# Graph layer with residual norm: source rows of nine edge tiles fetched by SyncE instead of GpSimd

### What does this kernel compute?

```python
out_deg = jnp.maximum(jax.ops.segment_sum(ones, src, num_segments=n), 1.0)
in_cnt = jax.ops.segment_sum(ones, dst, num_segments=n)
t1 = feat @ W1
msg = t1[src] + feat[src] * feat[dst] @ W2
scale = jnp.sqrt(out_deg[src]) * jnp.sqrt(out_deg[dst])
msg = msg / scale[:, None]
agg = jax.ops.segment_sum(msg, dst, num_segments=n)
embed = jnp.where(in_cnt[:, None] > 0, t1 + agg, jnp.zeros_like(t1))
embed = embed + b
embed = jax.nn.leaky_relu(embed, negative_slope=0.01)
norm = jnp.linalg.norm(embed, axis=1, keepdims=True)
embed = embed / jnp.maximum(norm, 1e-12)
x = _layernorm(x + embed, axis=-1)
```

### What was edited?

Nine tiles are no longer gathered by GpSimd: 30, 32 and 34, and 58, 84, 110, 136, 162 and 188. SyncE makes a copy of the source list in DRAM at dense step 9. From dense step 12 on it fetches five rows of the first three tiles in each dense step, and later, while pairs run, ten rows of one of the other six in each pair step. It reads up to sixteen indices at a time into registers and issues one DMA of one row (1 KB) for each. The row of partition 0, which carries the sum of the tile before, is not fetched. Consumers of these tiles wait on semaphores of their own.

```diff
+    ROWS_DENSE = [2 * p for p in (15, 16, 17)]
+    ROWS_PAIRS = [2 * p for p in range(29, 98, 13)]
+    BY_ROW = ROWS_DENSE + ROWS_PAIRS
+    FETCH_FROM, PER_DENSE, PER_PAIR, GROUP = 12, 5, 10, 16
...
+    src_rows = nc.dram_tensor("source_rows", (USED * P,), I32).ap()
...
-            return s_xsin[t % 8], 16 * (min(t, USED - 1 - (USED - 1 - t) % 8) // 8 + 1)
+            if t in BY_ROW:
+                i = BY_ROW.index(t)
+                return s_xsrow[i % 2], 16 * TE * (i // 2 + 1)
+            return s_xsin[t % 8], 16 * gathers_to(t)
+
+        def gathers_to(t):
+            return sum(1 for k in range(t % 8, t + 1, 8) if k < USED and k not in BY_ROW)
...
+            def fetch_rows(n, tiles):
+
+                done = P * BY_ROW.index(tiles[0])
+                for k in range(fetched[0], min(fetched[0] + n, done + P * len(tiles))):
+                    i, e = k // P, k % P
+                    t = BY_ROW[i]
+                    if e == 0:
+                        if i >= 2:
+                            sp.wait_ge(s_xsrow[i % 2], 16 * TE * (i // 2))
+                        if t // 2 >= XP:
+                            sp.wait_ge(s_sums, t // 2 - XP + 1)
+                        fetched[0] = k + 1
+                        continue
+                    if not rows:
+                        size = GROUP - e % GROUP
+                        if not loaded:
+                            sp.wait_ge(s_src_rows, 16)
+                            loaded.append(t)
+                        _, values = nc.values_load_multi_w_load_instructions(
+                            src_rows[t * P + e:t * P + e + size].rearrange("(o e) -> o e", o=1),
+                            engines=[mybir.EngineType.SP], min_val=0, max_val=N - 1,
+                            skip_runtime_bounds_check_because="every source is a node of the graph, 0 to N - 1")
+                        rows.extend(values)
+                    sp.dma_start(xs[e:e + 1, t % KX, :], x[bass.ds(rows.pop(0), 1), :]).then_inc(s_xsrow[i % 2], 16)
+                    fetched[0] = k + 1
+
             def dense_step(c):
                 if is_chunk(c + AHEAD):
                     load(c + AHEAD)
+                if c >= FETCH_FROM:
+                    fetch_rows(PER_DENSE, ROWS_DENSE)
 
             def pair_step(q):
                 if is_pair(q + NK):
                     load_keys(q + NK)
+                if fetched[0] < P * len(BY_ROW):
+                    t = BY_ROW[fetched[0] // P]
+                    if t in ROWS_PAIRS and (fetched[0] % P > 0 or q >= t // 2 - XP + 3):
+                        fetch_rows(PER_PAIR, [t])
 
             for kind, n in order:
                 if kind == "dense":
+                    if n == 9:
+                        sp.dma_start(src_rows[P:(USED - 1) * P].rearrange("(t e) -> t e", e=P),
+                                     bass.AP(tensor=src.tensor, offset=TE - 1, ap=[[TE, USED - 2], [1, P]])
+                                     ).then_inc(s_src_rows, 16)
...
                 for t in (2 * p, 2 * p + 1):
-                    if t >= 8:
-                        pool.wait_ge(s_xsin[t % 8], 16 * (t // 8))
+                    if t in BY_ROW:
+                        continue
+                    if gathers_to(t - 8) > 0:
+                        pool.wait_ge(s_xsin[t % 8], 16 * gathers_to(t - 8))
```

More of the change, by code:

```diff
@@ L254, in gnn_resnorm @@
         s_xsin = sems("s_xsin", 8)
+        s_src_rows = sem("s_src_rows")
+        s_xsrow = sems("s_xsrow", 2)
         s_xdin = sems("s_xdin", 8)
@@ L349, in _ @@
             sp.dma_start(keys[0:P].rearrange("(t e) -> t e", e=P), rows_k[REST - 1:REST, 1, :]).then_inc(s_keys, 16)
+            fetched = [0]
+            rows = []
+            loaded = []
+            def fetch_rows(n, tiles):
[22 more added lines that the diff above has]
+                    fetched[0] = k + 1
             def dense_step(c):
```

### What does the profiler show before the change?

The page is one execution under the profiler, slowest core; times in us unless marked ns, Lnnn a source line. Parts: engine busy times, 40 slices in busy tenths (PEclk is TensorE's granted clock), DMA queues, the critical chain, the costliest instruction groups (busy, mean ns, idle before and its releaser), DMA issues.

```text
span 1266.5 us, 16375 instructions
## 1 busy us (share of the span) xinstructions
PE 762.5 (60%) x3665; PEld 515.7 (41%) x3665; DVE 1030.2 (81%) x3336; ACT 866.7 (68%) x2192; POOL 953.5 (75%) x995
## 2 busy tenths in 40 slices
PE   3875000021123333333059999999999999999980
PEld 1442000010012222222036767666767766776760
DVE  6998999999999999999956666667666667666671
ACT  3797888878878877788875555655555665555561
POOL 7777777777777777777777777777777777777775
PEclk9897555555566666666669999999999999999995
DMA  8576999999999999999943333333433443333321
GB/s 292 176 280 239 354 416 410 387 403 379 383 393 377 384 361 365 367 354 342 338 143 96 103 109 113 113 116 117 117 117 118 120 122 120 119 119 118 109 94 68
DMA packets 87513, 292.91 MB, mean 231 GB/s; under 512 B 29265, under 2 KB 43962, under 8 KB 62584
## 3 DMA queue, kind: packets, MB, share of 16 engines
q1 hardware_dynamic: 32072, 116.46, 26.2%
q10 hardware_dynamic: 14368, 102.81, 19.5%
q0 software_dynamic: 40976, 72.60, 18.9%
HBM read 168.19 MB, written 128.72 MB: 234 GB/s over the span
## 4 chain that ended last, share of the span: by engine, by line
DVE 45%; PE 40%; DMA 5%; issue 3%; ACT 3%; POOL 3%; ACTq 0%; SPq 0%; POOLq 0%; DVEq 0%
PE ps L951 22%; DVE bst L764 16%; DVE xy L707 16%; PE ps L923 7%; PE ps L912 6%; DMA out_dram<-xd,six 4%; DVE oh_lo L685 3%; PE ps L936 3%; ACT xy L478 2%; PE ps L945 2%; POOL out_dram L427 2%; DVE oh_hi L683 1%; DVE var L754 1%; POOL xs L397 1%; DVE rstd L773 1%
## 5 line engine op out<-in xcount | busy, mean ns | idle before, releaser
L416 POOL DMA_INDIRECT look<-degree_root_table,tix x394 | 372.3, 945 | 120.1 <-issue 120.1
L478 ACT ACTIVATE xy<-xy,nmr,rstd 128x256 f32<-128x256 f32 (+1 forms) x783 | 404.3, 587 | 35.2 <-DVE nmr L728 25.3
L951 PE MATMUL ps<-w_sb,ab 128*128 128x256 f32 x1584 | 392.6, 404 | 0.0
L912 PE MATMUL ps<-xs,match 128*1 128x256 f32 x394 | 123.8, 397 | 415.8 <-ACT xs L537 262.3
L951 PEld LDWEIGHTS ps<-w_sb,ab 128*128 128x128 f32 x1584 | 310.1, 201 | 67.2 <-issue 24.6
L764 DVE BATCH_NORM_STATS2 bst<-xy 128x6 f32<-128x256 f32 (+1 forms) x783 | 282.8, 402 | 0.0
L427 POOL DMA_INDIRECT out_dram<-xd,six x197 | 197.8, 1004 | 60.1 <-issue 51.9
L397 POOL DMA_INDIRECT xs<-in_x_dram,rix x197 | 193.9, 984 | 60.5 <-issue 57.3
L707 DVE TENSOR_TENSOR xy<-xy,ps 128x2048 f32<-128x2048 f32 x98 | 222.5, 2270 | 0.0
L408 POOL DMA_INDIRECT xd<-in_x_dram,rix x182 | 173.3, 952 | 55.5 <-issue 55.5
L912 PEld LDWEIGHTS ps<-xs,match 128*1 128x1 f32 x394 | 17.3, 81 | 468.2 <-issue 467.5
(11 more groups left out here) (84 smaller groups left out, 923.8 us busy)
## 6 DMA issues: line engine op xcount, KB each, us to landing
xy<-in_x_dram SPq DMA_DIRECT2D x97, 1024.0 KB, 9.3
out_dram<-xy ACTq DMA_DIRECT2D x97, 1024.0 KB, 9.0
kr<-edge_keys SPq DMA_DIRECT2D x99, 128.0 KB, 3.1
look<-degree_root_table,tix POOLq DMA_INDIRECT x394, 6.2
xs<-in_x_dram,rix POOLq DMA_INDIRECT x197, 3.0
out_dram<-xd,six POOLq DMA_INDIRECT x197, 2.4
xd<-in_x_dram,rix POOLq DMA_INDIRECT x182, 3.2
xy<-in_x_dram SPq DMA_DIRECT2D x1, 672.0 KB, 8.3
```

The source lines that it names most:

```text
L416: nc.gpsimd.indirect_dma_start(look[:, t, k:k + 1], None, table, bass.IndirectOffsetOnAxis(ap=tix[:, t, k:k + 1], axis=0)).then_inc(s_look ...
L478: ins = nc.scalar.activation(xy[0:pc, slot, r, :], xy[0:pc, slot, r, :], ACT.Identity, scale=rstd[0:pc, slot, r:r + 1], bias=nmr[0:pc, slo ...
L912: nc.tensor.matmul(ps_c, match[:, t // 2 % NM, t % 2, 0:1], xs[:, t % KX, :], start=True, stop=True).then_inc(s_csum, 1)
L951: last = nc.tensor.matmul(acc, ab[:, q % NA, m, h, k, :], w_sb[:, m, k, :], start=False, stop=(h == 1 and m == 1 and k == KB - 1))
```

### What were the times without the change?

| what | value |
|---|---|
| time, median of three runs | 1268.57 us (1268.45 to 1269.05) |
| profiled execution: own time, span | 1268.3 us, 1266.5 us |
| mean granted TensorE clock | 0.799 |
| PE busy | 762.5 us (60%) |
| DVE busy | 1030.2 us (81%) |
| ACT busy | 866.7 us (68%) |
| POOL busy | 953.5 us (75%), 995 instructions |
| gathers of sources on POOL (L397) | 197, mean 984 ns |

### What was expected?

The prediction took GpSimd, behind TensorE in the pair steps, to end last; of 11.4 us of gathers removed, 9.6 counts before scatters catch up with ScalarE: 1268.57 - 9.6 = 1259.0 us, within 1257.0 to 1280.0.

### Did it help?

The edit hardly moved the run time (-0.34%).

The changed kernel takes 1264.67 us (median of 15 runs, 1262.05 to 1267.31) against 1269.09 us of the kernel before on the same chip (1268.13 to 1269.69): 4.4 us less, ratio 0.9966 with a 95% interval of 0.9959 to 0.9974. The runs of the changed kernel lie over 5.3 us, those of the kernel before over 1.6 us. The profiled execution took 1262.16 us, with a span of 1260.4 us.

What follows compares the result with a forecast made beforehand.

Steps and rivals of the forecast that it cites:

- GpSimd's part: Dense and pair steps: nine gathers off GpSimd, three at 1.23 us and six at 1.28, together 11.4 us, of which 9.6 counts.
- The tail: Kernel end: after a pair done at 1235.25 us, nine scatters follow at about 1.29 us each, the last starting near 1245.6.
- the one on the dense steps: Dense steps: five rows a step join DMA engines at share 1.01, but VectorE sets the pace, at 99.97 of 100 us.
- SyncE's free time in the pair steps: Pair steps: SyncE idles 6.3 us a pair; ten issues take 3.2, leaving some 3 for unpriced register reads and address work.
- The rival put at 1305 us: Pair steps: a row costs SyncE 0.59 us plus its read, keys come late through 78 pairs; slower overall was given 0.26.

### Why the prediction had GpSimd's gain and missed the price in the dense steps

The forecast was 1259.0 us, a gain of 9.6 us, and the kernel took 1264.67, 4.4 us under the kernel before. The time lay inside the wide range given, 1257.0 to 1280.0; the gain was less than half of the forecast. The main cause is reads of row indices that held SyncE while loads of x were due, above all the first read of a tile.

- **GpSimd's part held.** The forecast took nine gathers off GpSimd, 11.4 us in all, and cut that to 9.6 because the last scatters would catch up with ScalarE and then follow it. With the three tiles of the dense steps (30, 32 and 34) brought in by 24 plain transfers of neighbouring rows, so that nothing else disturbed these steps, the kernel took 1258.95 us, 10.1 us under the kernel before, and the last scatter started at 1246.65 us, where 1245.6 was forecast. The tail ran as foreseen, too: ScalarE was done with the fifth pair from the end at 1236.07 us, and nine scatters followed at 1.29 us each. In the changed kernel itself GpSimd waits up to 1.8 us at a time for ScalarE near the end.

- **The step that failed is the one on the dense steps**, in which all of x streams through a ring of seven buffers: that VectorE sets the pace there, busy 99.97 of 100 us, and so what SyncE takes on does not count. VectorE stays busy only while the loads of x come in time, and SyncE issues those loads in the same order of work as the row fetches. The forecast measured SyncE's free time in the pair steps, 6.3 us a pair, and looked for trouble there; the reads of indices into registers it left without a price, and in the dense steps it put them at nothing. Where the free time was measured, it sufficed: TensorE stayed full through the pair steps, busy 485.00 of 485 us from 655 to 1140 us. In the dense steps a read took a median of 4.3 us, and the first read of each tile 9.0 to 9.4 us in the trace. Around one of these SyncE issued no load for 10.9 us, while a dense step takes 5.27 us. Three of the next four adds of the constant row on VectorE waited, 2.7 us together, and the last dense add started 4.0 us late.

- **The main cause of the lost half** is this first read of a tile, 15 indices from the list's second place in the tile, three times in the dense steps. Made a read of sixteen from the head of the tile, with nothing else changed, it took 2.2, 3.4 and 6.2 us there, and the kernel took 1260.34 us, 9.2 us under the kernel before on the same chip, against 4.4 and 4.95 us in two measurements of the change, the second on another chip. Four of its five runs took 1258.81 to 1260.76 us, and none of the 25 runs of the change was under 1261.71; the fifth, 1265.01 us, stood 2.4 us late before the first row was fetched. Against the second measurement that gives back 4.3 of the roughly 5 us that were missing. In the traces of the change only the first two of the three long reads made adds late; at the third, 9.4 us long, the adds were 3.9 us late before and after. In the kernel before, the loads landed 0.7 and 4.0 us ahead of their adds at the first two places and 7.2 us at the third. That this margin decides is read from the traces and was not tried.

- **The long reads act together with the row issues.** With the reads left as they were, but most rows brought in by a few plain transfers, the kernel took 1260.37 us, 8.7 us under the kernel before, so the reads without the issues cost some 1.4 us, within the spread of its runs. Without any reads in the dense steps but with all 381 one-row transfers it took 1260.32 us, 10.05 us under the kernel before; that was on another chip, where the kernel before is 1.3 us slower, so a cost of the issues of about 1 us stays open. Together they cost 5 us. What the traces show fits a ring that falls behind and catches up slowly. After the gap the next loads leave only behind five more row issues, 1.9 to 3.1 us each step. SyncE's spare time, its wait for a free buffer between 150 and 640 us, is 441.6 us in the kernel before, 409.7 with neither reads nor one-row issues, 312.3 with the issues alone, 276.9 with the reads alone and 144.2 with both. That this is how they add up was not tried by itself.

- **The rival put at 1305 us did not occur.** In it the keys come late through the pair steps because a row costs SyncE 0.59 us and its read besides. Five rows take 1.87 us, 0.37 us each, and ten with a read of 2.0 us fit into the 6.6 us of a pair. The first read of a tile, 6.2 to 6.4 us, does not fit with its rows, but TensorE did not wait behind it either.

- **Why a late dense step counts in full now.** Before, the last scatter on GpSimd started 14 us behind ScalarE's last tile, and from 24 us on GpSimd was never idle for more than 0.31 us between two of its DMAs, so by this trace several microseconds in the dense steps would have been free; no run tried that. With nine gathers gone GpSimd follows ScalarE at the end: in all six traces of such kernels the last scatter starts 4.5 us after ScalarE's last tile, which ends anywhere from 1242.16 to 1249.73 us. So a late dense add moves the end. The runs of the kernel before lie within 1.6 us, those of the change within 5.3. In the traces the dense adds stand up to 2.4 us earlier or later before the first row is fetched; what causes that is open.

### What carries over to other kernels?

An engine with free time may still have a deadline: before giving it work, look in each stage at how long it may stay away from what it already issues there, and price the longest single step of the new work, not the mean. When work is taken off the engine that ends last, look at which chain ends next and how much it may slip; here it took the end over with some 4 us of lateness already in it. Reads of indices into registers belong in the pricing like any other operation, and one of another size or starting place apart from the rest.

### What did the runs show of the hardware?

A read of 16 indices from DRAM into SyncE's registers took 1.9 to 2.1 us in most pair steps, with DMA engines at a share of 0.40, and 2.2 to 8.0 us in the dense steps, at about 0.98. A read of 15 indices that begins 4 bytes after the head of a tile took 6.0 to 6.7 us and 7.8 to 10.2 us there, in all the traces. Whether the count or the place makes it slow was not separated: the run that mended it changed both. The Trainium skill, in Runtime: NRT & Kernel Launch, section Instruction fetch mechanics, puts a register load at about 200 ns per register, even in bulk. By that, 16 would take an estimated 3.2 us. The trace does not agree: it is 0.13 us a register for whole reads in the pair steps and 0.41 for the read of 15, and the measurement decides.

One-row issues with a computed address cost SyncE 0.37 us each, 0.23 of it the issue itself:

```profile
L394 SPq FUSED_REGOPS  x390: 37/37/51, 162.0 to 639.5; - x195
L394 SPq MOVE xs<-in_x_dram x390: 29/29/39, 162.1 to 639.6; - x195
L394 SPq DMA_DIRECT2D xs<-in_x_dram x390: 224/228/982, 162.1 to 639.7; - x195
```
